# Query product with high and low input side by side in one 512-column matmul

## What was changed

The high and the low input of a row block stand side by side in one tile, x_parts, and one matmul of 512 columns multiplies the high weight with both; the low weight times the high input is added to the first half of the bank by a matmul of 256 columns. The last row block takes the two in the other order. A half of a pair of heads now fills a bank, and the two banks alternate from step to step instead of from pair to pair. ScalarE copies the second half of the bank to SBUF, VectorE adds it to the first, also into SBUF, and the rotation reads the sum there. The first step, q 0.0, keeps its 256-column matmuls in one half of the bank, which VectorE copies. Where a query step waited for the rotation of the pair before the last, it now waits for the sum of one pair earlier in the same bank. The list of steps is a new one.

```diff
@@ -53,7 +53,13 @@
 ORDER_OF_WORK = """
-    W0.9 X0 X1 W2.3 W3.5 k0 H0 H1 q0.0 q0.1 q1.0 B k1 q1.1 q2.0 q2.1 q3.0 q3.1 q4.0 q4.1 k2 k3 k4 k5 k6 k7 q5.0 KF q5.1 v0 v1 S0 v2 v3 S1 U0 q6.0 q6.1 q7.0 q7.1 T0 q8.0 q8.1 q9.0 U1 S2 v4 v5 v6 v7 q9.1 S3 VF T1 q10.0 U2 q10.1 q11.0 T2 q11.1 q12.0 U3 q12.1 q13.0 T3 S4 o0.0 o0.1 o1.0 q13.1 S5 o1.1 U4 q14.0 q14.1 o2.0 T4 q15.0 U5 o2.1 S6 q15.1 T5 o3.0 o3.1 o4.0 PV0.0 U6 PV0.1 PV0.2 o4.1 o5.0 o5.1 T6 o6.0 S7 o6.1 o7.0 U7 PV0.3 PV0.4 o7.1 o8.0 o8.1 T7 o9.0 o9.1 o10.0 PV1.0 PV1.1 PV1.2 o10.1 o11.0 o11.1 PV0.5 PV1.3 o12.0 o12.1 o13.0 PV1.4 PV1.5 o13.1 o14.0 o14.1 PV1.6 PV1.7 s0 PV1.8 o15.0 o15.1 PV1.9 PV1.10 PV0.6 PV0.7 PV0.8 PV0.9 PV0.10 PV0.11 PV0.12 s1 PV0.13 PV0.14 PV1.11 s2 PV0.15 PV1.12 PV1.13 PV1.14 Y0 PV1.15 L0 s3 G0 W4.9 R0 Y1 I0 W5.14 L1 s4 O0 s5 s6 F0.0.0 G1 F0.0.1 R1 F0.1.0 I1 s7 F0.1.1 O1 F1.0.0 F1.0.1 F1.1.0 F1.1.1
+    W0.4 W2.6 X0 X1 H0 H1 q0.0 q0.1 W3.1 k0 B k1 q1.0 q1.1 k2 q2.0 q2.1 q3.0 q3.1 q4.0 q4.1 k3 k4 k5 k6 k7 q5.0 KF q5.1 q6.0 S0 q6.1 U0 v0
+    S1 v1 q7.0 q7.1 q8.0 T0 q8.1 U1 q9.0 q9.1 v2 v3 v4 S2 T1 v5 v6 v7 S3 q10.0 U2 q10.1 q11.0 T2 VF q11.1 o0.0 o0.1 q12.0 U3 q12.1 q13.0 S4
+    T3 q13.1 U4 o1.0 S5 o1.1 o2.0 q14.0 o2.1 T4 q14.1 q15.0 U5 o3.0 o3.1 o4.0 q15.1 o4.1 o5.0 S6 T5 o5.1 PV0.0 o6.0 o6.1 U6 PV0.1 S7 o7.0
+    PV0.2 PV0.3 T6 o7.1 o8.0 U7 PV0.4 o8.1 o9.0 PV0.5 T7 o9.1 o10.0 PV0.6 PV1.0 PV1.1 PV1.2 PV1.3 PV1.4 o10.1 PV1.5 PV0.7 o11.0 o11.1 PV1.6
+    PV1.7 PV0.8 o12.0 o12.1 o13.0 PV0.9 PV0.10 PV0.11 o13.1 o14.0 PV0.12 o14.1 o15.0 o15.1 PV0.13 PV1.8 s0 PV0.14 PV0.15 PV1.9 PV1.10 PV1.11
+    Y0 PV1.12 L0 PV1.13 G0 PV1.14 s1 s2 s3 s4 s5 s6 s7 PV1.15 W4.15 R0 Y1 I0 W5.2 L1 O0 G1 F0.0.0 R1 F0.0.1 I1 F0.1.0 F0.1.1 F1.0.0 F1.0.1
+    O1 F1.1.0 F1.1.1
 """
@@ -72,7 +78,7 @@
 SPLIT_AT = {step: n for n, step in enumerate(SPLITS)}
-PE_US = {"W": 0.107, "X": 0.9, "B": 0.5, "H": 0.88, "q": 2.62, "k": 0.79, "v": 0.79, "KF": 1.75, "VF": 0.9, "S": 0.8, "U": 0.45, "T": 0.45, "o": 0.79, "s": 0.0, "PV": 1.28,
+PE_US = {"W": 0.107, "X": 0.9, "B": 0.5, "H": 0.88, "q": 2.52, "k": 0.79, "v": 0.79, "KF": 1.75, "VF": 0.9, "S": 0.8, "U": 0.45, "T": 0.45, "o": 0.79, "s": 0.0, "PV": 1.28,
          "Y": 0.9, "L": 0.45, "G": 0.2, "R": 0.15, "I": 0.85, "O": 0.6, "F": 1.71}
 CONTEXT_BEFORE, TABLES_BEFORE, SMALL_BEFORE = ("k", 0), 6, 20
 X_BEFORE = {("o", PAIRS - 1, 0): 0, ("s", 0): 1}
@@ -144,7 +150,7 @@
         elif kind == "B":
             needs += [("deviation", 0, t) for t in range(NT)] + [("x_low", t) for t in range(NT)]
         elif kind == "q":
-            needs.append(ahead(("rotate", rest[0] - 2), rest[1] == 0 and rest[0] >= 2))
+            needs.append(ahead(("q_sum", rest[0] - 1, rest[1]), rest[0] >= 1))
         elif kind == "KF":
             needs.append(("keys_out",))
         elif kind == "VF":
@@ -198,7 +204,11 @@
     task(("rotate_keys",), "dve", 4.0, [("KF",), ("tables_in",)])
     task(("values_in",), "act", 0.6, [("VF",)])
     for p in range(PAIRS):
-        task(("rotate", p), "dve", 2.1, [("q", p, 1), ahead(("S", (p - Q_BUFS) // 2), p >= Q_BUFS), ("scale_tables",)])
+        for c in range(2):
+            if (p, c) != (0, 0):
+                task(("q_lo", p, c), "act", 0.36, [("q", p, c), ahead(("q_sum", p - 1, c), p)])
+            task(("q_sum", p, c), "dve", 0.37, [ahead(("q_lo", p, c), (p, c) != (0, 0)), ("q", p, c), ahead(("rotate", p - 1), p)])
+        task(("rotate", p), "dve", 2.2, [("q_sum", p, 1), ahead(("S", (p - Q_BUFS) // 2), p >= Q_BUFS), ("scale_tables",)])
     for g in range(GROUPS):
         task(("mask", g), "dve", 0.6, [("S", g), ahead(("U", g - 1), g)])
         task(("shift", g), "dve", 1.45, [("U", g), ahead(("T", g - 1), g)])
@@ -366,13 +376,15 @@
     queries = ExitStack()
     w_hi, w_lo = (sb(name, [P, SPLIT, WIDTH], F32R, queries) for name in ("w_hi", "w_lo"))
-    x_hi, x_lo = (sb(name, [P, KT, T], F32R, queries) for name in ("x_hi", "x_lo"))
+    x_parts = sb("x_parts", [P, KT, 2, T], F32R, queries)
+    x_hi, x_lo = x_parts[:, :, 0, :], x_parts[:, :, 1, :]
     keys = sb("keys", [P, HKV, 2, SK], stack=queries)
     turned = sb("turned", [P, Q_BUFS, 2, T], stack=queries)
     by_sin = sb("by_sin", [P, 2, T], stack=queries)
     context = sb("context", [P, KT, SK], stack=queries)
     scores_t = sb("scores_t", [P, 2, T], stack=queries)
     probs = sb("probs", [P, NT, 4, SK], stack=queries)
+    q_lo, q_sum = (sb(name, [P, 2, T], stack=queries) for name in ("q_lo", "q_sum"))
     queries.close()
     w_sign = sb("w_sign", [P, KT, D], F32R)
@@ -396,7 +408,7 @@
     score_banks = ctx.enter_context(nc.psum_tensor("score_banks", [P, 2, CW], F32))
     banks = banks[:4] + [score_banks[:, i] for i in range(2)] + banks[4:]
     sum_scratch = [banks[t][:] for t in range(NT)]
-    q_ps = [banks[i][:].rearrange("p (c t) -> p c t", c=2) for i in (0, 1)]
+    q_ps = [banks[i][:].rearrange("p (h t) -> p h t", h=2) for i in (0, 1)]
     k_turned_ps = [banks[2], banks[3]]
     s_ps, ut_ps = score_banks[:, :, 0:T], banks[7][:].rearrange("p (i t) -> p i t", i=2)
     rstd_ps = banks[7][:, 0:T]
@@ -575,12 +589,6 @@
     @block.tensor
     def _(pe):
-        def three(acc, hi, lo, rhs_hi, rhs_lo, first, last):
-
-            pe.matmul(acc, hi, rhs_hi, start=first, stop=False)
-            pe.matmul(acc, hi, rhs_lo, start=False, stop=False)
-            return pe.matmul(acc, lo, rhs_hi, start=False, stop=last)
-
         def turn_rows(t):
             for k in range(KT):
@@ -621,11 +629,14 @@
                     last = pe.matmul(q_ps[0][:, 0, :], lo[:, k, :], x_hi[:, k, :], start=False, stop=k == KT - 1)
                 last.then_inc(half_done, 1)
                 return
-            if c == 0:
-
-                wait(pe, rope_read, p - 1)
+
+
+            wait(pe, q_sum_ready, 2 * p + c - 1)
             for k in range(KT):
-                last = three(q_ps[p % 2][:, c, :], hi[:, k, :], lo[:, k, :], x_hi[:, k, :], x_lo[:, k, :], k == 0, k == KT - 1)
+                if k < KT - 1:
+                    pe.matmul(q_ps[c], hi[:, k, :], x_parts[:, k], start=k == 0, stop=False)
+                last = pe.matmul(q_ps[c][:, 0, :], lo[:, k, :], x_hi[:, k, :], start=False, stop=False)
+            last = pe.matmul(q_ps[c], hi[:, KT - 1, :], x_parts[:, KT - 1], start=False, stop=True)
             last.then_inc(half_done, 1)
         def context_product(step):
@@ -719,7 +730,7 @@
             if p == 0:
                 if t == 0:
-                    pe.wait_ge(rope_read, PAIRS)
+                    pe.wait_ge(q_sum_ready, 2 * PAIRS)
                 else:
                     pe.wait_ge(shifted_ready, GROUPS)
@@ -861,6 +872,12 @@
             act.wait_ge(v_turned, 1)
             nc.scalar.copy(values[:], v_turned_ps[:].rearrange("p (g s) -> p g s", s=SK)).then_inc(values_ready, 1)
+        def query_low(p, c):
+            act.wait_ge(half_done, finished(("q", p, c)))
+
+            wait(act, q_sum_ready, 2 * p + c - 1)
+            nc.scalar.copy(q_lo[:, c], q_ps[c][:, 1, :]).then_inc(q_lo_ready, 1)
+
         def exponentials(g):
             act.wait_ge(shifted_ready, g + 1)
             nc.scalar.activation(probs[:], probs[:], ACT.Exp).then_inc(exps_ready, 1)
@@ -1017,20 +1034,30 @@
                 nc.vector.tensor_tensor(x_lo[at], xt_ps[t][j][:].rearrange("p (k t) -> p k t", k=4), x_hi[at].bitcast(F32),
                                         ALU.subtract).then_inc(x_lo_ready, 1)
+        def add_query_parts(p, c):
+            if (p, c) == (0, 0):
+                dve.wait_ge(half_done, finished(("q", 0, 0)))
+                nc.vector.tensor_copy(q_sum[:, 0], q_ps[0][:, 0, :]).then_inc(q_sum_ready, 1)
+                return
+            dve.wait_ge(q_lo_ready, 2 * p + c)
+
+            wait(dve, rope_read, p)
+            nc.vector.tensor_tensor(q_sum[:, c], q_ps[c][:, 0, :], q_lo[:, c], ALU.add).then_inc(q_sum_ready, 1)
+
         def rotate(p):
             def table(n):
                 return cos_sin_q[:, n].unsqueeze(1).to_broadcast([P, 2, T])
             if p == 0:
                 dve.wait_ge(tables_scaled, 1)
-            dve.wait_ge(half_done, finished(("q", p, 1)))
+            dve.wait_ge(q_sum_ready, 2 * p + 2)
             if p >= Q_BUFS:
                 dve.wait_ge(s_done, (p - Q_BUFS) // 2 + 1)
             to = turned[:, p % Q_BUFS]
-            nc.vector.tensor_tensor(to, q_ps[p % 2], table(0), ALU.mult)
+            nc.vector.tensor_tensor(to, q_sum[:], table(0), ALU.mult)
             wait(dve, rot_ready, p)
-            nc.vector.tensor_tensor(by_sin[:], q_ps[p % 2], table(1), ALU.mult).then_inc(rope_read, 1)
+            nc.vector.tensor_tensor(by_sin[:], q_sum[:], table(1), ALU.mult).then_inc(rope_read, 1)
             dve.wait_ge(rope_read, p + 1)
             nc.vector.tensor_tensor(to[:, 0], to[:, 0], by_sin[:, 1], ALU.subtract)
             nc.vector.tensor_tensor(to[:, 1], to[:, 1], by_sin[:, 0], ALU.add).then_inc(rot_ready, 1)
```

(8 more changed lines are left out.)

## The program it belongs to

```python
    x = x + tanh(g_xattn[0]) * xattn(layernorm(x), ctx_4096, mask, wq, wk, wv, wo)
    x = x + tanh(g_ffn[0]) * ffn(layernorm(x), weight, bias, gate_w, in_scale, out_scale)

def xattn(query, ctx, mask, wq, wk, wv, wo):        # 32 query heads, 8 key heads, 128 wide
    q = rope(heads(query @ wq, 32))                 # (4, 32, 512, 128)
    k = rope(repeat(heads(ctx @ wk, 8), 4))         # 64 keys
    v = repeat(heads(ctx @ wv, 8), 4)
    attn = softmax(q @ k.T / sqrt(128) + mask)
    return merge(attn @ v) @ wo

def rope(x):                                        # halves of the 128 of a head
    x1, x2 = x[..., :64], x[..., 64:]
    return concatenate([x1 * cos - x2 * sin, x2 * cos + x1 * sin])

def ffn(x, weight, bias, gate_w, in_scale, out_scale):
    routing = softmax(x @ gate_w.T)                 # 8 experts
    return (x * (routing @ in_scale)) @ sign(weight).T * (routing @ out_scale) + bias
```

## The kernel as it stood

| | |
|---|---|
| time, median of 3 runs | 249.01 us (247.83 to 249.56) |
| profiled execution: its own time | 247.91 us |
| profiled execution: span of the slowest core | 246.2 us (cores 243.9 to 246.2) |
| TensorE busy | 231.4 us, 94% |
| TensorE weight loads | 177.7 us, 72% |
| VectorE busy | 165.4 us, 67% |
| ScalarE busy | 86.0 us, 35% |
| share of TensorE in the chain that ended last | 90% |
| granted TensorE clock | 0.996 to 1.000 |
| HBM | 208 GB/s over the span |

### One profiled run, no edit

The page is one execution under the profiler, slowest core; times in us unless marked ns, Lnnn a source line. Parts: engine busy times, 40 slices in busy tenths (PEclk is TensorE's granted clock), DMA queues, the critical chain, the costliest instruction groups (busy, mean ns, idle before and its releaser), DMA issues.

```text
span 246.2 us, 4606 instructions; the slowest of 8 cores (243.9 to 246.2 us)
## 1 busy us (share of the span) xinstructions
PE 231.4 (94%) x1554; PEld 177.7 (72%) x1554; DVE 165.4 (67%) x271; ACT 86.0 (35%) x122; POOL 6.2 (3%) x11
## 2 busy tenths in 40 slices
PE   0889999999999999999999999999999999979992
PEld 0769899676799958999578765546556788857871
DVE  0777996429998597899988887777333021778772
ACT  2563431213434233444531133346356160023310
POOL 0004000000000000000000000020000000000000
PEclk9999999999999999999999999999999999999999
DMA  5999999299998259971499756999999311000112
GB/s 139 279 323 324 339 343 304 86 261 305 354 335 272 81 131 258 315 250 76 105 268 284 268 154 214 277 306 291 337 329 335 147 33 56 0 0 4 43 43 85
DMA packets 15349, 51.41 MB, mean 209 GB/s; under 512 B 2096, under 2 KB 2608, under 8 KB 15280
## 3 DMA queue, kind: packets, MB, share of 16 engines
q1 hardware_dynamic: 15184, 51.06, 66.4%
q10 hardware_dynamic: 144, 0.07, 0.2%
HBM read 50.08 MB, written 1.05 MB: 208 GB/s over the span
## 4 chain that ended last, share of the span: by engine, by line
PE 90%; DMA 4%; DVE 2%; issue 1%; SPq 1%; ACT 0%; DVEq 0%; ACTq 0%
PE bank L580 12%; PE bank L582 12%; PE bank L581 12%; PE bank L711 12%; PE bank L644 6%; DMA w_raw<-in_weights 4%; PE score_banks L679 3%; PE score_banks L730 3%; PE bank L730 3%; PE score_banks L731 3%; PE score_banks L734 3%; PE bank L731 3%; PE bank L734 3%; PE bank L803 2%; PE bank L697 2%; PE bank L690 2%
## 5 line engine op out<-in xcount | busy, mean ns | idle before, releaser
L580 PE MATMUL bank<-x_hi,w_hi 128*128 128x256 f32 x248 | 71.4, 288 | 0.0
L582 PE MATMUL bank<-x_hi,w_lo 128*128 128x256 f32 x248 | 70.2, 283 | 0.0
L581 PE MATMUL bank<-x_lo,w_hi 128*128 128x256 f32 x248 | 70.2, 283 | 0.0
L827 ACT CAST w_hi<-w_raw 128x1024 fp32r<-128x1024 f32 x32 | 33.5, 1048 | 50.7 <-PE bank L582 26.1
L580 PEld LDWEIGHTS bank<-x_hi,w_hi 128*128 128x128 f32 x248 | 47.5, 192 | 3.6 <-issue 3.6
L581 PEld LDWEIGHTS bank<-x_lo,w_hi 128*128 128x128 f32 x248 | 47.6, 192 | 0.0
L582 PEld LDWEIGHTS bank<-x_hi,w_lo 128*128 128x128 f32 x248 | 47.5, 192 | 0.0
L974 DVE TENSOR_TENSOR w_lo<-w_raw,w_hi 128x1024 fp32r<-128x1024 f32 x32 | 38.5, 1219 | 1.4 <-ACT w_hi L827 1.4
L1095 DVE TENSOR_TENSOR vw_lo<-bank,vw_hi 128x512 fp32r<-128x512 f32 x32 | 21.7, 688 | 21.4 <-ACT vw_hi L885 21.1
L711 PE MATMUL bank<-w_raw,values 128*64 128x512 f32 x128 | 30.6, 604 | 0.0
L885 ACT CAST vw_hi<-bank 128x512 fp32r<-128x512 f32 x32 | 18.6, 585 | 32.9 <-PE bank L711 23.0
(11 more groups left out here) (140 smaller groups left out, 287.8 us busy)
## 6 DMA issues: line engine op xcount, KB each, us to landing
w_raw<-in_weights SPq DMA_DIRECT2D x88, 512.0 KB, 8.0
rows<-in_x SPq DMA_DIRECT2D x2, 512.0 KB, 6.7
x<-in_x SPq DMA_DIRECT2D x2, 512.0 KB, 9.6
out_y<-w_raw SPq DMA_DIRECT2D x4, 256.0 KB, 2.0
w_raw<-in_bias SPq DMA_DIRECT2D x1, 512.0 KB, 3.6
rows<-in_scales SPq DMA_DIRECT2D x1, 384.0 KB, 12.1
context<-in_ctx_t SPq DMA_DIRECT2D x1, 256.0 KB, 8.0
cos_sin_q<-in_cos_sin_q SPq DMA_DIRECT2D x1, 256.0 KB, 13.3
```

The costliest lines, as they stand in the source:

```text
L580: pe.matmul(acc, hi, rhs_hi, start=first, stop=False)
L581: pe.matmul(acc, hi, rhs_lo, start=False, stop=False)
L582: return pe.matmul(acc, lo, rhs_hi, start=False, stop=last)
L827: nc.scalar.copy(split_of(w_hi, step), raw_of(step)).then_inc(act_high, 1)
```

## A guess before measuring

The prediction took TensorE as the limit during the query steps, between about 20 and 142 us. It summed 249.0 - 3.3 (wide product) + 1.2 (stalls) - 0.4 (step order) = 246.5 us, range 243.8 to 250.0.

## Measured

Slower: a run takes 0.68% more time than it did.

The changed kernel takes 250.81 us (median of 14 runs, 249.4 to 282.15; the long one was disturbed and is left out of the ratio) against 248.93 us before in the same session. The ratio is 1.0068, 95% interval 1.0045 to 1.0090: 0.7% slower, about 1.7 us. The forecast was 246.5 us. The profiled execution took 249.49 us, its slowest core 247.9 us, against 246.2 us before.

The account below looks back on a forecast made before the run.

Parts of the forecast that it names:

- the wide product: In 31 query steps on TensorE, a 512-column matmul (0.227 us) replaces two of 256 (0.240 us): 3.3 us less.
- stalls: Small TensorE waits as query banks are emptied within one step, behind weight splits: 1 to 1.5 us, 1.2 in the sum.
- a new step order taken as about neutral: Head gains under 0.5 us, tail about even; 0.4 us less in the sum.
- under 0.5 us gained: At the head: first weight arrives earlier, but the key product that filled that gap is done later.
- about even: At the end: two small routing products move ahead of the last attention product, with about no net effect.
- Load and queue on VectorE: Sums add 13 us to VectorE; a bank must be emptied within 2.78 us, copy and sum queuing behind weight splits.
- The slower side: VectorE becomes the limit, TensorE waits about 0.3 us per step, 9 us, giving 255 us; slower by over 1%: 0.12.

## Afterwards

### Why the prediction was wrong

The prediction had 246.5 us: 3.3 us less from the wide product, 1.2 us more from stalls, 0.4 us less from a new step order taken as about neutral. The time rose by 0.7%, about 1.7 us (ratio 1.0068, 1.0045 to 1.0090).

**The main cause is the new step order, and the step that failed is the one that took it as neutral.** The kernel before with nothing but the new order took 252.02 us against 248.97, ratio 1.0135 (1.0103 to 1.0166): by the ratio 3.4 us lost, against the 0.4 us of gain that the prediction booked for it. Against that run the wide product with its copies and sums wins 0.67%, 1.7 us, which leaves the 1.7 us by which the kernel is slower.

**Why the order costs.** Three parts, read from the two traces of the slowest cores.
- At the head the prediction had under 0.5 us gained, as the query weight now arrives first. In fact a query step that covered the statistics on VectorE has moved behind them; TensorE waits 1.5 us for the deviation (L606 <- POOL rstd in its waits) and is 1.7 us behind.
- Changes between narrow products (64 rows or columns) and full ones cost 0.20 us on the way to full (0.43 against 0.23 us for the first 512-column matmul) and 0.15 on the way to narrow (1.01 against 0.86 us a step). The new order has 25 narrow groups for 19: about 2 us. Behind a narrow product four transposes cost only 0.15 us more. The prediction had not counted these changes, though its own trace shows them (0.32 against 0.12 us for the first 256-column matmul, 1.01 and 0.86 for narrow steps).
- At the tail the prediction had "about even". On a core at full clock the work behind the last attention product is 1.4 us shorter and the routing products ahead of it 0.7 us longer, a small gain. But TensorE now idles more between 219 and 227 us, and on three of the eight profiled cores its granted clock then falls to about 0.5, the 1.2 GHz level, which costs them 1.5 us. 68 of 104 core records of the timed runs show a mean clock under 0.9935, and the slowest core is among them in 11 of 13 runs; of the kernel before it is 1 of 56 records in one session and 7 of 184 in another. With transposes put into these waits, and nothing else changed, it was 25 of 80, and the time 250.15 us, ratio 1.0042 for 1.0068; the intervals overlap, so the clock is shown and its price in the time is not. The Trainium skill, "TensorE: Matmul & The Clock Gate", section "What's actually happening", says that the clock has these two levels and that recent activity of the array chooses between them; the traces agree, at 1.00, and at 0.50 to 0.52 between 225 and 228 us, behind the sparse stretch.

The head and the changes of shape could not be undone singly. With the old head and the rest new the kernel took 251.56 us, with five narrow groups joined 252.15, both slower than the changed kernel: TensorE got new waits for VectorE, 2.6 us and 2.2 us of them. So their sizes are read from the traces and not shown by a run; the 3.4 us of the whole order are, with the low clock in them.

**The gain was mis-sized: 3.3 us forecast, 1.7 measured.** The arithmetic was right in kind, a pair of 256-column matmuls becomes one of 512, but the prediction took 0.227 us for the latter from other products, between 195 and 199 us. In the query steps it costs 0.233. With that the sum is 8 x (0.233 + 0.120) = 2.82 us a step, exactly what the trace of the changed kernel shows, and 31 x 0.056 = 1.7 us. Saving 7 ns instead of 13 on each pair halves the term. Why it costs 0.233 is open. It is not the DMA traffic: a query step without any took 2.81 us, one beside a full stream 2.78, and in the trace of the kernel before six such matmuls took 1.40 us and the next six 1.36, with the DMA engines full beside both. Nor is it mainly the alternation of widths: with the products of a step grouped by width it took 2.80 us, and the kernel 250.46 us. The Trainium skill, same page, section "Back-to-back issue gap", gives N / 2.4 + 2.5 ns for an isolated matmul, 216 ns at 512 columns and 109 at 256, and about 131 ns at 512 for a stream of weight loads and matmuls; the traces here, which are such a stream, have 227 to 233 and 118 to 120, and the measurement decides.

**The stalls: forecast 1.2 us, measured none, and for a reason that the prediction half saw.** Load and queue on VectorE were right: 31 sums of 0.419 us, 13.0 us in all, and a bank that must be emptied within one step. In the old order that queue costs more than forecast: with the new product and the old order the kernel took 254.71 us, ratio 1.0236, and TensorE waited 3.9 us for sums. In the new order it waits for none on seven of the eight cores, and 0.2 us on one. VectorE's work between 60 and 140 us is 71.0 of 80 us, not 77.3, as some of it now lies ahead (15.3 us between 40 and 60, for 10.6 before) and some behind (43.5 us between 140 and 220, for 41.5). So the order is no needless part of the change: it costs 3.4 us by itself and saves the new product from being 2.4% slower. The prediction booked the removal of the stalls and forgot the bill for it.

**The slower side.** The prediction named VectorE as the limit, with 255 us, as the way to a slower kernel: TensorE would wait 0.3 us for a sum at each of the 31 steps, 9 us. The new product in the old order took 254.71 us, and TensorE did wait for sums, but 3.9 us in four places, up to 2.0 at once; that the two times agree is luck. The kernel as changed became slower in another way.

### What to carry to other kernels

A change that comes with a new order of work is two changes: price the order by itself, from where each engine waits at head and tail, how often the shape of the matmuls changes, and what filled the gaps that now stand open. Look for more than one price of an instruction before a small saving is built on it: the trace of the kernel before held 0.227 and 0.233 us for the same matmul, and that choice alone halved the gain. And here, where the added work went to an engine that was 86% busy beside a full TensorE, its cost was not its waits in the end but what the order paid to avoid them.

### What the runs showed of the hardware

- A full matmul behind a narrow one costs 0.20 us more than behind its like, at 256 columns (0.32 for 0.12 us) and at 512 (0.43 for 0.23), a group of four transposes 0.15 us more (0.59 for 0.44), and a narrow step behind a full one 0.15 us more (1.01 for 0.86).
- Matmuls of 512 columns with a new weight each cost 0.227 us apiece in some places and 0.233 in others, with the clock at 1.00. The DMA traffic does not decide it: six took 1.40 us at a DMA share of 0.99 and the next six 1.36 at 1.02, and a query step took 2.81 us at 0.00 and 2.78 at 0.92.
- The granted clock fell behind a stretch whose longest single gap was 1.0 us: on core 2 of the changed kernel TensorE was busy 2.60 and 1.61 of 3 us, then the clock was 0.52 for 3 us. With 27 transposes more in such gaps no core was under 1.00 between 219 and 238 us. Cores of one run differ: in the profiled execution of the changed kernel three of eight show it, with the same instructions on all.
